# The first silus, middles and third products of an FFN moved into the attention block ahead of it, and products halved around the attention's last tiles

## The chip, the cores and the metric

The kernel runs on one core of a Trainium2 chip. The metric is the device time of one execution in microseconds. TensorE, VectorE (DVE), ScalarE (ACT), GpSimd (POOL) and SyncE (SP, which only issues transfers here) run their own instruction lists in order and wait for one another through semaphores. Times called "at 675.4" are microseconds from the start of the profiled span.

## The reference

The input x has 2 sequences of 512 tokens with 512 features. It is normalised over its features, goes through attention and, independently, through a gated FFN with quantised weights; the FFN's output goes through a silu, is multiplied with the attention's output, and x is added.

```python
xn = _layernorm(x, axis=-1)
s = _L0_attn_ref(xn, wq, wk, wv, wo)    # 32 query heads, 8 key/value heads of 128, rotary, causal, window 128
g = _silu(_L0_ffn_ref(xn, ...))
x = x + s * g

# the FFN: weights are (integers - zeros) * scales, in groups of 128 rows
gate = jax.nn.silu(jnp.dot(x, gate_proj))   # 512 -> 1792
up = jnp.dot(x, up_proj)                    # 512 -> 1792
return jnp.dot(gate * up, down_proj)        # 1792 -> 512
```

## The kernel before

Every matrix product is made of three matmul passes: each operand is split into a high part (ScalarE copies it, rounded) and a low part (the difference, mostly on GpSimd), and the passes are high by low, low by high and high by high (`three_passes`, L34). The normalised x stands transposed in SBUF, in both parts, for all 1024 tokens.

Attention (`attention_block`, L354) goes over 8 key/value heads (first and last written out, six in a loop), in each over 2 sequences, in each over 4 tiles of 128 queries. Per tile TensorE turns the probabilities (L558), makes the scores of the next tile, one or two projections of the unit to come, the output projection of the tile before (`project_out`, L574) and weighs the values (`weigh_values`, L565). Around it VectorE folds the mask, takes the maximum, inverts sums and multiplies turned probabilities with the mask into `kept` (L886); ScalarE makes the exponentials, normalises, and splits `kept` and the output tile; GpSimd makes the low parts of the probabilities (L770). VectorE makes the output tile's low part (`lo_of_o`, L894), for which the next `project_out` waits, and adds that projection into `y` (`add_y`, L899).

The FFN (`ffn_block`, L170) goes over 7 pairs of 128 of its 1792 inner features. A pair has 4 entries e = 0 to 3, in `ORDER` (L85): two feature blocks by two halves of the tokens. An entry has a gate product and an up product of 12 matmuls each (`gate_up`, L73), a silu of the gate (L265), a middle, that is silu times up (L315), and the middle's split (L270, L294). After the first two entries of the next pair come the down products of the pair before (`down`, L242), added up in `acc` on VectorE. The weights come in pieces of 128 x 512 numbers: three transfers per piece (integers, zeros, scales) into a ring of three slots (`load`, L125; a load waits until the piece three before it is split), a subtraction and a multiplication on VectorE (`dequantise`, L145), the high part on ScalarE (L160), the low part on GpSimd (L164). Pieces of a pair are counted by `at`: -2 and -1 are the first gate and up pieces, 0 and 1 the second, 2 the first down piece, 3 and 4 the next pair's first gate and up pieces, 5 the second down piece.

The two are separate blocks: at the end of one every engine waits until all have arrived. The order of the work is written out by hand. Four pieces (at -2 to 1) are already dequantised and split during the last unit of attention (`FFN_AT`, L493; `EARLY`, L96), and four products, gate and up of e = 0 and 1, stand there (L641 to L645): one in each of the last four tiles, in the place where projections stand otherwise. The FFN block therefore begins on TensorE with e = 2. On GpSimd it begins with four memsets of `acc` (L307), and VectorE's first middle waits for them (L344).

The lines that set what this text follows:

```python
for at in range(-2, EARLY):                                        # L526, SP, end of attention
    fw.load(sp, 0, at, *fw.piece(at), 0)
elif not ahead and j < QB - 1:                                     # L641, TensorE, last unit, tiles j = 0 to 2
    ffn_product(*((0, GATE), (0, UP), (1, GATE))[j])
project_out(g, b, j)
if not ahead and j == QB - 1:
    ffn_product(1, UP)
weigh_values(n, unit, b, j)
```

Of the kernel before, what the change touches and what calls it, by code (L numbers as in the profile page):

```python
# [9 lines left out]
ALU = mybir.AluOpType  # L10
# [30 lines left out]
class Shared:  # L41
# [6 lines left out]
    def __init__(self, nc, ctx):  # L48
# [8 lines left out]
        self.w_lo = sb("w_lo", [P, 6, KT, P], F32R)  # L57
        self.ps = ctx.enter_context(nc.psum_tensor("ps", [P, 8, 512], F32))
# [5 lines left out]
        self.gu_ready = sem("gu_ready")  # L64

# [7 lines left out]
    def gate_up(self, pe, e, kind):  # L73
# [3 lines left out]
        for k in range(KT):  # L77
            last = three_passes(pe, self.ps[:, 2 * (e % 2) + kind, :], (self.w_hi[:, s, k, :], self.w_lo[:, s, k, :]),
                                (self.xt_hi[:, k, cols], self.xt_lo[:, k, cols]), k == 0, k == KT - 1)
        last.then_inc(self.gu_ready, 1)  # L80
# [15 lines left out]
EARLY = 2  # L96
# [73 lines left out]
def ffn_block(nc, sh, fw, x, out):  # L170
# [4 lines left out]
    with ExitStack() as ctx:  # L175
        sb = lambda name, shape, dt=F32: ctx.enter_context(nc.sbuf_tensor(name, shape, dt))
        sem = lambda name: ctx.enter_context(nc.semaphore(name))
        sil = sb("sil", [P, 2, 512])
        mid = sb("mid", [P, 2, 512])
# [6 lines left out]
        silu_done = sem("silu_done")  # L186
        mid_done = sem("mid_done")
# [29 lines left out]
        def _(sp):  # L217
            def body(n, last):
                for e in range(4):
                    for at, kind, ii, ahead in pieces(n, last, e):  # L220
                        fw.load(sp, n, at, kind, ii, n + ahead if ahead else n)
# [8 lines left out]
        def _(pe):  # L230
# [22 lines left out]
            def body(n, last):  # L253
                for e in range(2 if first(n) else 0, 4):
# [9 lines left out]
        def _(act):  # L264
            def silu(n, e):  # L265
                act.wait_ge(gu_ready, n * 8 + (2 * e + 1))
                wait(act, mid_done, n * 4 + (e - 1))
                act.activation(sil[:, e % 2, :], ps[:, 2 * (e % 2) + GATE, :], ACT.Silu).then_inc(silu_done, 1)

# [8 lines left out]
            def body(n, last):  # L278
                for e in range(4):
# [3 lines left out]
                    silu(n, e)  # L283
# [30 lines left out]
        def _(dve):  # L314
            def middle(n, e):  # L315
                dve.wait_ge(gu_ready, n * 8 + (2 * e + 2))
                dve.wait_ge(silu_done, n * 4 + (e + 1))
                wait(dve, mid_split, n * 4 + (e - 1))
                dve.tensor_tensor(mid[:, e % 2, :], sil[:, e % 2, :], ps[:, 2 * (e % 2) + UP, :], ALU.mult).then_inc(mid_done, 1)

# [15 lines left out]
            def body(n, last):  # L336
                for e in range(4):
                    for at, _kind, _ii, _ahead in pieces(n, last, e):
                        fw.dequantise(dve, n, at)
                    middle(n, e)  # L340
# [3 lines left out]
            dve.wait_ge(acc_done, ZEROED)  # L344
# [9 lines left out]
def attention_block(nc, sh, fw, x, wq, wk, wv, wo, cos_in, sin_in, causal_in, keep_in, ident_in):  # L354
# [11 lines left out]
    with ExitStack() as ctx:  # L366
# [17 lines left out]
        cos = sb("cos", [P, SEQ])  # L384
        sin = sb("sin", [P, SEQ])
        kept = sb("kept", [P, 2, GQ * P])
# [106 lines left out]
        FFN_AT = {(0, 3): (-2,), (1, 0): (-1,), (1, 1): (0,), (1, 2): (1,)}  # L493
# [10 lines left out]
        def _(sp):  # L504
# [21 lines left out]
            for at in range(-2, EARLY):  # L526
                fw.load(sp, 0, at, *fw.piece(at), 0)

        @block.tensor
        def _(pe):  # L530
# [69 lines left out]
            def ffn_product(e, kind):  # L600

                if (e, kind) == (1, UP):

                    pe.wait_ge(kept_done, UNITS * (2 * QB - 1))
# [403 lines left out]
```

## Time and profile before

| | us |
|---|---|
| median of 3 runs (919.76 to 920.03) | 920.01 |
| the profiled execution | 920.5 |
| its span | 918.7 |
| TensorE busy | 879.1 (96%) |
| VectorE busy | 656.0 (71%) |
| GpSimd busy | 460.9 (50%) |
| ScalarE busy | 449.5 (49%) |

The span is what the profiler saw of the core's instructions; the execution's own time is 1.8 us longer. Busy time on TensorE counts matmuls that overlap as one; a restart after a hole carries the length of the hole and what ended it in brackets. Times on the other engines are those of single instructions.

### The profile page before, as it was taken

What the parts mean: (1) busy time and instruction counts of PE and PEld (TensorE: products, weight loads), DVE (VectorE), ACT (ScalarE), POOL (GpSimd) and SP (SyncE); (2) the same over time, 40 slices, a digit from 0 to 9 for tenths busy, and PEclk for the clock granted to TensorE, in tenths of its full rate; (3) what the DMA queues carried; (4) which work ended last, traced back from release to release, by engine and by line L of the source; (5) the groups of instructions that cost most, each with busy time, mean ns of one, the idle gap of its engine ahead of it and who ended that gap; (6) DMA issues with size and microseconds to landing.
All of it is one profiled execution on the core that took longest, in us unless ns stands there. A gap on an engine that the chain in (4) does not pass through costs nothing. (4 is left out here: it accounts for less than half of the span.)

```text
span 918.7 us, 14390 instructions
## 1 busy us (share of the span) xinstructions
PE 879.1 (96%) x4384; PEld 741.6 (81%) x4384; DVE 656.0 (71%) x1069; ACT 449.5 (49%) x1241; POOL 460.9 (50%) x358
## 2 busy tenths in 40 slices
PE   4779999999999999999999999999988999999996
PEld 3668888888888888888888888888766888888885
DVE  7867778687777877877777787778645656666656
ACT  3345565655556566555656656564633223223223
POOL 3344554555465555446455545644436435435436
PEclk9989999999999999999999999999999999999998
DMA  8010110101011011101101100112107565446442
GB/s 242 10 57 24 36 43 28 35 26 44 23 34 46 23 34 36 33 23 45 35 23 45 34 23 23 23 37 68 35 1 200 132 184 160 108 144 171 136 162 92
DMA packets 84443, 61.43 MB, mean 67 GB/s; under 512 B 3648, under 2 KB 71616, under 8 KB 84416
## 3 DMA queue, kind: packets, MB, share of 16 engines
q1 hardware_dynamic: 83696, 59.98, 22.9%
q10 hardware_dynamic: 720, 1.11, 0.3%
q8 instruction: 14, 0.23, 0.1%
q14 instruction: 13, 0.11, 0.0%
HBM read 58.98 MB, written 2.10 MB: 66 GB/s over the span
## 5 line engine op out<-in xcount | busy, mean ns | idle before, releaser
L36 PE MATMUL ps<-xt_hi,w_lo 128*128 128x512 f32 x608 | 239.6, 394 | 9.4 <-DVE work L867 3.8
L37 PE MATMUL ps<-xt_lo,w_hi 128*128 128x512 f32 x608 | 237.7, 391 | 0.0
L38 PE MATMUL ps<-xt_hi,w_hi 128*128 128x512 f32 x608 | 237.3, 390 | 0.0
L768 POOL TENSOR_TENSOR q_lo<-work,q_hi 128x512 fp32r<-128x512 f32 x64 | 82.8, 1293 | 173.7 <-ACT q_hi L659 173.7
L773 POOL TENSOR_TENSOR pt_lo<-kept,pt_hi 128x512 fp32r<-128x512 f32 x112 | 142.8, 1293 | 32.0 <-ACT pt_hi L680 32.0
L36 PEld LDWEIGHTS ps<-xt_hi,w_lo 128*128 128x128 f32 x608 | 114.8, 189 | 34.3 <-issue 9.5
L38 PEld LDWEIGHTS ps<-xt_hi,w_hi 128*128 128x128 f32 x608 | 114.4, 188 | 24.5
L37 PEld LDWEIGHTS ps<-xt_lo,w_hi 128*128 128x128 f32 x608 | 114.8, 189 | 21.3
L669 ACT ACTIVATE probs<-ps,neg_max 128x128 f32<-128x128 f32 x256 | 90.7, 366 | 58.2 <-DVE neg_max L880 58.2
L680 ACT ACTIVATE pt_hi<-kept 128x512 fp32r<-128x512 f32 x112 | 69.2, 633 | 67.7 <-DVE kept L890 67.7
L36 PE MATMUL ps<-wo_hi,o_lo 128*128 (+1 forms) x256 | 99.8, 390 | 2.5 <-issue 2.5
L38 PE MATMUL ps<-wo_hi,o_hi 128*128 (+1 forms) x256 | 99.6, 389 | 0.0
L37 PE MATMUL ps<-wo_lo,o_hi 128*128 (+1 forms) x256 | 99.6, 389 | 0.0
L675 ACT ACTIVATE probs<-probs,inv 128x128 f32<-128x128 f32 x256 | 81.6, 390 | 17.1 <-DVE inv L884 17.1
L167 POOL TENSOR_TENSOR w_lo<-work,w_hi 128x512 fp32r<-128x512 f32 x42 | 57.2, 1366 | 58.9 <-ACT w_hi L162 58.9
L659 ACT ACTIVATE q_hi<-work 128x512 fp32r<-128x512 f32 x64 | 40.5, 632 | 93.5 <-DVE work L867 93.5
L890 DVE TENSOR_TENSOR kept<-ps,keep_sb 128x512 f32<-128x512 f32 x112 | 72.6, 684 | 16.8 <-PE ps L562 16.8
L896 DVE TENSOR_TENSOR o_lo<-ps,o_hi 128x512 fp32r<-128x512 f32 x64 | 44.3, 692 | 53.8 <-ACT o_hi L684 53.8
L298 POOL TENSOR_TENSOR mid_lo<-mid,mid_hi 128x512 fp32r<-128x512 f32 x28 | 43.7, 1561 | 67.4 <-ACT mid_hi L276 67.4
L36 PE MATMUL ps<-k_hi,q_lo 128*128 128x256 f32 (+1 forms) x256 | 76.5, 299 | 0.0
L486 POOL TENSOR_TENSOR w_lo<-work,w_hi 128x512 fp32r<-128x512 f32 x48 | 61.6, 1292 | 24.9 <-ACT w_hi L481 24.9
L37 PE MATMUL ps<-k_lo,q_hi 128*128 128x256 f32 (+1 forms) x256 | 72.1, 282 | 0.0
(80 smaller groups left out, 1720.8 us busy)
## 6 DMA issues: line engine op xcount, KB each, us to landing
work<-L_attn_wq SPq DMA_DIRECT2D x32, 256.0 KB, 2.8
work<-L_attn_wo SPq DMA_DIRECT2D x32, 256.0 KB, 2.7
work<-L_ffn_gate_w SPq DMA_DIRECT2D x14, 256.0 KB, 3.8
work<-L_ffn_gate_z SPq DMA_DIRECT2D x14, 256.0 KB, 4.7
work<-L_ffn_gate_s SPq DMA_DIRECT2D x14, 256.0 KB, 5.7
work<-L_ffn_up_w SPq DMA_DIRECT2D x14, 256.0 KB, 4.1
work<-L_ffn_up_z SPq DMA_DIRECT2D x14, 256.0 KB, 4.6
work<-L_ffn_up_s SPq DMA_DIRECT2D x14, 256.0 KB, 4.9
```

The lines of the kernel that those rows point to most:

```text
L36: pe.matmul(out, stat[1], mov[0], start=first, stop=False)
L37: pe.matmul(out, stat[0], mov[1], start=False, stop=False)
L38: return pe.matmul(out, stat[0], mov[0], start=False, stop=last)
L167: pool.tensor_tensor(lo, self.sh.dq(at % Shared.DQ), hi.bitcast(F32), ALU.subtract).then_inc(self.sh.w_split, 1)
L486: pool.tensor_tensor(lo, raw[p % RING][:, :], hi.bitcast(F32), ALU.subtract).then_inc(w_split, 1)
L669: act.activation(probs[:, h, :], ps_score[:, h, 1, :], ACT.Exp, bias=neg_max[:, h:h + 1], accum_out=total[:, h:h + 1]).then_inc(exp_done, 1)
L675: act.activation(probs[:, h, :], probs[:, h, :], ACT.Copy, scale=inv[:, h:h + 1]).then_inc(probs_ready, 1)
L680: act.activation(pt_hi[:, w, :], kept[:, w, :], ACT.Copy).then_inc(pt_hi_done, 1)
L768: pool.tensor_tensor(lo, roped[:, (5 * b + i) % 2, :], hi.bitcast(F32), ALU.subtract).then_inc(rope_split, 1)
L773: pool.tensor_tensor(pt_lo[:, w, :], kept[:, w, :], pt_hi[:, w, :].bitcast(F32), ALU.subtract).then_inc(pt_split, 1)
L890: dve.tensor_tensor(kept[:, w, :].rearrange("p (h c) -> p h c", h=GQ), ps_pt.rearrange("p (h c) -> p h c", h=GQ), keep[:, w, :].unsqueeze( ...
L896: dve.tensor_tensor(o_lo[:, j % 2, :, :], ps_o.rearrange("p (h c) -> p h c", h=GQ), o_hi[:, j % 2, :, :].bitcast(F32), ALU.subtract).then_ ...
```

## The change

The FFN's silus now write into `tables`, the memory that holds the cosine and sine tables during attention, and its middles into `kept`; both belong to the shared tensors. The silu and the middle become methods of the shared object, and those of the entries 0 and 1 of the first pair stand at the end of the attention block. TensorE's second gate product and second up product are cut into halves (`ks`), which stand around the turn of the last tile's probabilities, and around the last weighing. The gate and up products of e = 2 follow the last output projection, ahead of the block's end. The first down piece (at 2) is dequantised and split in the last tile of attention, and SP issues the loads of pieces 2 to 4 at the end of its list for the attention block. VectorE's wait for the memsets stands behind the first pair.

```diff
+        self.tables = sb("tables", [P, 2, SEQ])
+        self.kept = sb("kept", [P, 2, GQ * P])
...
-    def gate_up(self, pe, e, kind):
+    def gate_up(self, pe, e, kind, ks=range(KT)):
...
+        if ks[-1] == KT - 1:
+            last.then_inc(self.gu_ready, 1)
+
+    def silu(self, act, n, e):
+        act.wait_ge(self.gu_ready, n * 8 + (2 * e + 1))
+        wait(act, self.mid_done, n * 4 + (e - 1))
+        act.activation(self.tables[:, e % 2, :], self.ps[:, 2 * (e % 2) + GATE, :], ACT.Silu).then_inc(self.silu_done, 1)
+
+    def middle(self, dve, n, e):
+        dve.wait_ge(self.gu_ready, n * 8 + (2 * e + 2))
+        dve.wait_ge(self.silu_done, n * 4 + (e + 1))
+        dve.tensor_tensor(self.kept[:, e % 2, :], self.tables[:, e % 2, :], self.ps[:, 2 * (e % 2) + UP, :],
+                          ALU.mult).then_inc(self.mid_done, 1)
...
-EARLY = 2
+EARLY = 3
+EARLY_LOADS = 5
+EARLY_PRODUCTS = 3
+EARLY_MIDDLES = 2
...
+                        if first(n) and at < EARLY_LOADS:
+                            continue
                         fw.load(sp, n, at, kind, ii, n + ahead if ahead else n)
...
-                for e in range(2 if first(n) else 0, 4):
+                for e in range(EARLY_PRODUCTS if first(n) else 0, 4):
                     gate_up(n, e)
...
-                    middle(n, e)
+                    if not first(n) or e >= EARLY_MIDDLES:
+                        wait(dve, mid_split, n * 4 + (e - 1))
+                        sh.middle(dve, n, e)
...
-            dve.wait_ge(acc_done, ZEROED)
+                if first(n):
+                    dve.wait_ge(acc_done, ZEROED)
...
-        FFN_AT = {(0, 3): (-2,), (1, 0): (-1,), (1, 1): (0,), (1, 2): (1,)}
+        FFN_AT = {(0, 3): (-2,), (1, 0): (-1,), (1, 1): (0,), (1, 2): (1,), (1, 3): (2,)}
...
-            for at in range(-2, EARLY):
-                fw.load(sp, 0, at, *fw.piece(at), 0)
+            for at in range(-2, 0):
+                fw.load(sp, 0, at, *FIRST[at + 2], 0)
+            for at, (kind, ii, pair) in enumerate(IN_BODY[:EARLY_LOADS]):
+                fw.load(sp, 0, at, kind, ii, pair)
...
+                    if (e, kind) == (2, GATE):
+                        pe.wait_ge(sh.silu_done, 1)
+                    if (e, kind) == (2, UP):
+                        pe.wait_ge(sh.mid_done, 1)
...
-                        elif not ahead and j < QB - 1:
-                            ffn_product(*((0, GATE), (0, UP), (1, GATE))[j])
+                        elif not ahead and j < QB - 2:
+                            ffn_product(0, (GATE, UP)[j])
+                        elif not ahead:
+
+                            ffn_product(1, GATE, range(2) if j < QB - 1 else range(2, KT))
                         project_out(g, b, j)
                         if not ahead and j == QB - 1:
-                            ffn_product(1, UP)
+                            ffn_product(1, UP, range(2))
                         weigh_values(n, unit, b, j)
+                        if not ahead and j == QB - 1:
+                            ffn_product(1, UP, range(2, KT))
...
             project_out(NKV - 1, 1, QB)
+            ffn_product(2, GATE)
+            ffn_product(2, UP)
...
-            act.activation(preload[:, 1:2], root[:, 0:1], ACT.Silu)
+            act.wait_ge(proj_drained, UNITS * PROJ)
+            for e in range(EARLY_MIDDLES):
+                sh.silu(act, 0, e)
...
+            dve.wait_ge(pt_split, UNITS * (2 * QB - 1))
+            for e in range(EARLY_MIDDLES):
+                sh.middle(dve, 0, e)
             add_y(NKV - 1, 1, QB)
```

Three places show how the instructions move; a row is a line of the program, the operation, what it writes and reads, and the semaphores it waits for. On TensorE, around the end of the attention block (the two branches), there stood ahead of it the last matmuls of the output projection (`wo` and `o`), and behind it the gate product of e = 2 (`xt` and `w`):

```order
L36 MATMUL ps<-wo_hi,o_lo 128x512
L37 MATMUL ps<-wo_lo,o_hi 128x512
L38 MATMUL ps<-wo_hi,o_hi 128x512
L366 UNCONDITIONAL_BRANCH
L229 UNCONDITIONAL_BRANCH [waits barrier_Pool_Activation_PE_DVE_SP_release]
L36 MATMUL ps<-xt_hi,w_lo 128x512 [waits silu_done,ffn_w_split]
```

Now the last matmuls of a product stand there, the up product of e = 2, and behind the end comes the gate product of e = 3:

```order
L36 MATMUL ps<-xt_hi,w_lo 128x512
L37 MATMUL ps<-xt_lo,w_hi 128x512
L38 MATMUL ps<-xt_hi,w_hi 128x512
L380 UNCONDITIONAL_BRANCH
L250 UNCONDITIONAL_BRANCH [waits barrier_Pool_Activation_PE_DVE_SP_release]
L36 MATMUL ps<-xt_hi,w_lo 128x512 [waits silu_done,ffn_w_split]
```

The wait for the block's end has moved behind two products of 12 matmuls each.

On VectorE, from the last tile of attention to the FFN's second entry, there stood (`y`: the output projection added, `o_lo`: the output tile's low part, `mid`: the middles, `work`: a weight piece dequantised):

```order
L890 TENSOR_TENSOR kept<-ps,keep_sb 128x512 [waits pt_ready]
L890 TENSOR_TENSOR kept<-ps,keep_sb 128x512
L910 TENSOR_TENSOR y<-ps,y 128x512 [waits y_ready]
L896 TENSOR_TENSOR o_lo<-ps,o_hi 128x512 [waits o_hi_done]
L910 TENSOR_TENSOR y<-ps,y 128x512 [waits y_ready]
L366 UNCONDITIONAL_BRANCH
L313 UNCONDITIONAL_BRANCH [waits barrier_Pool_Activation_PE_DVE_SP_release]
L319 TENSOR_TENSOR mid<-sil,ps 128x512 [waits silu_done,gu_ready,acc_done]
L319 TENSOR_TENSOR mid<-sil,ps 128x512 [waits silu_done,gu_ready]
L152 TENSOR_TENSOR work<-work 128x512 [waits ffn_w_split,ffn_raw_in1]
L154 TENSOR_TENSOR work<-work 128x512 [waits zero_off]
```

Now:

```order
L919 TENSOR_TENSOR kept<-ps,keep_sb 128x512
L173 TENSOR_TENSOR work<-work 128x512 [waits ffn_w_split,ffn_raw_in1,rope_split]
L175 TENSOR_TENSOR work<-work 128x512 [waits zero_off]
L939 TENSOR_TENSOR y<-ps,y 128x512 [waits y_ready]
L925 TENSOR_TENSOR o_lo<-ps,o_hi 128x512 [waits o_hi_done]
L96 TENSOR_TENSOR kept<-tables,ps 128x512 [waits silu_done,gu_ready,pt_split]
L96 TENSOR_TENSOR kept<-tables,ps 128x512 [waits silu_done,gu_ready]
L939 TENSOR_TENSOR y<-ps,y 128x512 [waits y_ready]
L380 UNCONDITIONAL_BRANCH
L330 UNCONDITIONAL_BRANCH [waits barrier_Pool_Activation_PE_DVE_SP_release]
L173 TENSOR_TENSOR work<-work 128x512 [waits ffn_w_split,ffn_raw_in2]
L175 TENSOR_TENSOR work<-work 128x512 [waits zero_off]
```

Right behind the mask's products the first down piece is dequantised, ahead of `o_lo`; both middles stand ahead of the block's end, and the first work behind it is the dequantisation of the next pair's gate piece.

On GpSimd, at the same place (`pt_lo`: the probabilities' low part, `w_lo`: a weight piece's, `mid_lo`: a middle's), there stood:

```order
L773 TENSOR_TENSOR pt_lo<-kept,pt_hi 128x512 [waits pt_hi_done] x2
L366 UNCONDITIONAL_BRANCH
L292 UNCONDITIONAL_BRANCH [waits barrier_Pool_Activation_PE_DVE_SP_gather]
L307 MEMSET ffn_acc 128x1024 x4
L298 TENSOR_TENSOR mid_lo<-mid,mid_hi 128x512 [waits mid_hi_done] x2
L167 TENSOR_TENSOR w_lo<-work,w_hi 128x512 [waits ffn_w_hi_done] x2
L298 TENSOR_TENSOR mid_lo<-mid,mid_hi 128x512 [waits mid_hi_done]
```

Now:

```order
L802 TENSOR_TENSOR pt_lo<-kept,pt_hi 128x512 [waits pt_hi_done] x2
L188 TENSOR_TENSOR w_lo<-work,w_hi 128x512 [waits ffn_w_hi_done]
L380 UNCONDITIONAL_BRANCH
L309 UNCONDITIONAL_BRANCH [waits barrier_Pool_Activation_PE_DVE_SP_gather]
L324 MEMSET ffn_acc 128x1024 x4
L315 TENSOR_TENSOR mid_lo<-kept,mid_hi 128x512 [waits mid_hi_done] x2
L188 TENSOR_TENSOR w_lo<-work,w_hi 128x512 [waits ffn_w_hi_done]
L315 TENSOR_TENSOR mid_lo<-kept,mid_hi 128x512 [waits mid_hi_done]
```

The first down piece's low part has moved ahead of the block's end; the memsets and the splits of the middles stay behind it, and behind them comes the low part of the next pair's gate weights.

## Rows read from the trace of the kernel before

**Rows 1.** The page's head and its busy times by engine (share of the span, instructions).

```profile
span 918.7 us, 14390 instructions
...
PE 879.1 (96%) x4384; PEld 741.6 (81%) x4384; DVE 656.0 (71%) x1069; ACT 449.5 (49%) x1241; POOL 460.9 (50%) x358
```

**Rows 2.** Windows: stretch, length; busy us (count) of PE, PEld, DVE, ACT, POOL; PEclk.

```profile
60.00:640.00 580.00, 580.00 (x3039) 495.79 (x3038) 446.55 (x775) 341.94 (x1017) 312.25 (x246) 1.00 0.12 34
...
675.00:709.24 34.24, 27.84 (x119) 21.34 (x118) 15.46 (x18) 10.96 (x18) 17.67 (x15) 1.00 0.45 118
...
709.24:905.00 195.76, 195.76 (x865) 162.07 (x864) 119.07 (x144) 49.87 (x85) 86.43 (x61) 1.00 0.51 143
```

**Rows 3.** Timeline of TensorE: start, us, line, operation, [hole before it, what ended it].

```profile
668.04 0.40 PE L36 MATMUL ps<-xt_hi,w_lo 128*128 128x512 f32 x1
...
674.88 0.60 PE L562 MATMUL ps<-ident_sb,probs 128*128 128x128 f32 x4
...
676.50 0.47 PE L36 MATMUL ps<-wo_hi,o_lo 128*128 128x512 f32 x1 [1.02 <-issue]
...
683.19 0.39 PE L38 MATMUL ps<-pt_hi,v_hi 128*128 128x512 f32 x1
...
685.04 0.47 PE L36 MATMUL ps<-wo_hi,o_lo 128*128 128x512 f32 x1 [1.46 <-issue]
...
689.82 0.47 PE L36 MATMUL ps<-xt_hi,w_lo 128*128 128x512 f32 x1 [1.78 <-ACT sil L268]
...
693.56 0.47 PE L36 MATMUL ps<-xt_hi,w_lo 128*128 128x512 f32 x1 [0.77 <-DVE mid L319]
...
703.06 0.49 PE L36 MATMUL ps<-xt_hi,w_lo 128*128 128x512 f32 x1 [1.06 <-POOL w_lo L167]
...
706.38 0.50 PE L36 MATMUL ps<-xt_hi,w_lo 128*128 128x512 f32 x1 [0.31 <-POOL w_lo L167]
...
709.24 0.40 PE L36 MATMUL ps<-w_hi,mid_lo 128*128 128x512 f32 x1
```

**Rows 4.** Timeline of ScalarE and VectorE around the last tiles' outputs and the block's end.

```profile
673.38 0.63 ACT L162 ACTIVATE w_hi<-work 128x512 fp32r<-128x512 f32 x1
...
675.71 0.69 DVE L896 TENSOR_TENSOR o_lo<-ps,o_hi 128x512 fp32r<-128x512 f32 x1 [1.30 <-ACT o_hi L684]
...
683.62 0.60 ACT L684 ACTIVATE o_hi<-ps 128x512 fp32r<-128x512 f32 x1 [5.36 <-PE ps L38]
...
684.23 1.28 ACT L761 ACT_TABLE_LOAD   x1
...
688.08 0.69 DVE L910 TENSOR_TENSOR y<-ps,y 128x512 f32<-128x512 f32 x1 [3.14 <-PE ps L38]
...
689.08 0.60 ACT L268 ACTIVATE sil<-ps 128x512 f32<-128x512 f32 x1 [3.35 <-PEq L366]
```

**Rows 5.** Timeline of GpSimd: two weight splits, the last probabilities, the memsets, the gate weights.

```profile
656.76 1.29 POOL L167 TENSOR_TENSOR w_lo<-work,w_hi 128x512 fp32r<-128x512 f32 x1 [3.12 <-ACT w_hi L162]
...
674.09 1.29 POOL L167 TENSOR_TENSOR w_lo<-work,w_hi 128x512 fp32r<-128x512 f32 x1 [2.50 <-ACT w_hi L162]
...
677.74 2.53 POOL L773 TENSOR_TENSOR pt_lo<-kept,pt_hi 128x512 fp32r<-128x512 f32 x2 [2.36 <-ACT pt_hi L680]
...
689.06 3.63 POOL L307 MEMSET ffn_acc<- 128x1024 f32 x4 [8.79 <-POOLq L366]
...
701.14 1.79 POOL L167 TENSOR_TENSOR w_lo<-work,w_hi 128x512 fp32r<-128x512 f32 x1 [2.02 <-ACT w_hi L162]
```

**Rows 6.** Timeline of VectorE: the dequantisation beside that split.

```profile
701.12 0.69 DVE L152 TENSOR_TENSOR work<-work 128x512 f32<-128x512 int32 x1
...
701.84 1.64 DVE L154 TENSOR_TENSOR work<-work 128x512 f32<-128x512 f32 x1
```

**Rows 7.** Timeline of SP's queue: its first transfer behind the block's end.

```profile
689.05 0.34 SPq L135 DMA_DIRECT2D work<-L_ffn_down_w  x1
```

**Rows 8.** Chain that ended last: start, us, what; the gate weights' scales behind the block's end.

```profile
691.41 6.47 DMA work<-L_ffn_gate_s
```

More of the change, by code:

```diff
@@ L64, in __init__ @@
         self.gu_ready = sem("gu_ready")
+        self.silu_done = sem("silu_done")
+        self.mid_done = sem("mid_done")
     def raw(self, s):
@@ L71, in dq @@
         return self.work[:, 3 * self.RING + q, :]
-    def gate_up(self, pe, e, kind):
+    def gate_up(self, pe, e, kind, ks=range(KT)):
         ii, hf = ORDER[e]
         s, cols = FfnWeights.slot_of(kind, ii), slice(hf * 512, (hf + 1) * 512)
-        for k in range(KT):
+        for k in ks:
             last = three_passes(pe, self.ps[:, 2 * (e % 2) + kind, :], (self.w_hi[:, s, k, :], self.w_lo[:, s, k, :]),
                                 (self.xt_hi[:, k, cols], self.xt_lo[:, k, cols]), k == 0, k == KT - 1)
-        last.then_inc(self.gu_ready, 1)
+        if ks[-1] == KT - 1:
[9 more added lines that the diff above has]
+                          ALU.mult).then_inc(self.mid_done, 1)
 GATE, UP, DOWN = 0, 1, 2
@@ L185, in ffn_block @@
         ps_down = ps[:, 4:8, :]
-        silu_done = sem("silu_done")
-        mid_done = sem("mid_done")
+        silu_done, mid_done = sh.silu_done, sh.mid_done
         mid_hi_done = sem("mid_hi_done")
@@ L264, in _ @@
         def _(act):
[L265 to L268, printed above, removed]
             def hi_of_mid(n, e):
@@ L282, in body @@
                         fw.hi(act, n, at, kind, ii)
-                    silu(n, e)
+                    if not first(n) or e >= EARLY_MIDDLES:
+                        sh.silu(act, n, e)
                     for at, kind, ii, _ahead in split[1:]:
@@ L314, in _ @@
         def _(dve):
[L315 to L319, printed above, removed]
             def accumulate(after, t):
@@ L339, in body @@
                         fw.dequantise(dve, n, at)
-                    middle(n, e)
+                    if not first(n) or e >= EARLY_MIDDLES:
+                        wait(dve, mid_split, n * 4 + (e - 1))
+                        sh.middle(dve, n, e)
                     if e < 2 and not first(n):
@@ L383, in attention_block @@
         wo_lo = sb("wo_lo", [P, 2 * GQ * HID], F32R)
-        cos = sb("cos", [P, SEQ])
-        sin = sb("sin", [P, SEQ])
-        kept = sb("kept", [P, 2, GQ * P])
+        cos, sin = sh.tables[:, 0, :], sh.tables[:, 1, :]
+        kept = sh.kept
         causal = sb("causal_sb", [P, P])
@@ L598, in turn_x, with ffn_product @@
                     last.then_inc(turned, 1)
-            def ffn_product(e, kind):
-                if (e, kind) == (1, UP):
-                    pe.wait_ge(kept_done, UNITS * (2 * QB - 1))
-                pe.wait_ge(sh.w_split, kind + 1)
-                if (e, kind) == (0, GATE):
-                    pe.wait_ge(proj_drained, UNITS * PROJ)
-                sh.gate_up(pe, e, kind)
+            def ffn_product(e, kind, ks=range(KT)):
+                if ks[0] == 0:
+                    pe.wait_ge(sh.w_split, fw.index(0, kind if ORDER[e][0] else kind - 2) + 1)
+                    if (e, kind) == (0, GATE):
+                        pe.wait_ge(proj_drained, UNITS * PROJ)
+                    if (e, kind) == (1, UP):
+                        pe.wait_ge(kept_done, UNITS * (2 * QB - 1))
+                    if (e, kind) == (2, GATE):
+                        pe.wait_ge(sh.silu_done, 1)
+                    if (e, kind) == (2, UP):
+                        pe.wait_ge(sh.mid_done, 1)
+                sh.gate_up(pe, e, kind, ks)
             pe.wait_ge(ident_ld, 16)
```

3 lines of the change are left out of this document (1 added, 2 removed).

## The prediction

> **What bounds the kernel now.** The page first: TensorE is busy 879.1 of 918.7 us, 96% of the span, so the time is TensorE's work plus the holes in it [rows 1]. The windows then say where the holes are. From 60 to 640 us and from 709.24 to 905 us TensorE is busy every microsecond, at a granted clock of 1.00; from 675 to 709.24 us, where the attention block ends and the FFN block begins, it is busy 27.84 of 34.24 us [rows 2]. So every other engine matters only for what it makes TensorE wait in that seam. The timeline of TensorE names the holes by its restarts [rows 3]: 1.02 us (676.50), 1.46 (685.04), 1.78 (689.82), 0.77 (693.56), 1.06 (703.06) and 0.31 (706.38), 6.40 us together. What ends each, and what fills or keeps it, is the whole question; behind 709.24 nothing waits, so what is won by then arrives at the end, and what is given back before then is lost.
>
> **The change part by part.** I name a product by its number and kind: third gate is the gate product with e=2. A product is twelve matmuls; where TensorE never waits it makes 865 in 195.76 us [rows 2], 0.226 each, so a product takes 2.72 us and a half 1.36.
>
> *Products halved.* The second gate product, at 668.04 [rows 3], gives its second half to the place behind the last turn of probabilities. The rest of its tile is then through 1.36 us sooner: that turn starts at 673.52 instead of 674.88. It takes at most the 0.60 us of its row, the half 1.36, so TensorE reaches the out-projection by 675.5. That waits for the low part of the output tile, which stood at 675.71 and let TensorE go at 676.50, 0.79 later [rows 3, 4]. It can't move the full 1.36, since ScalarE splits an FFN weight from 673.38 to 674.01 [rows 4]; the split of the output starts there at 674.0, the DVE part 0.64 later, the out-projection may start at 675.4. The hole of 1.02 us closes; gain 1.1.
> In the last tile a half of the second up product stands ahead of the weighing and a half behind it. Weighing needs the probabilities' low parts from GpSimd, 677.74 to 680.27 before [rows 5], 1.1 sooner now, that is to 679.1. But VectorE now dequantises the first down piece right beside them (no max is left in this tile to keep it apart), and rows show what that costs: at 701.12 a subtraction of 0.69 us began on VectorE, the GpSimd operation of 701.14 took 1.79 us instead of the usual 1.27 (2.53 for two, same rows), and the multiplication behind it, 1.64 [rows 5, 6]. Two collisions put the second low part at 680.2. TensorE arrives at it at 680.3 (675.4; the out-projection 2.86, a dozen behind a hole like 706.38 to 709.24; the half 1.36; the first three weighings 0.68), so next to nothing is lost. The last weighing starts at 680.8; from there to the next out-projection it was 1.85 us (683.19 to 685.04), of which the half fills 1.36. The last out-projection starts at 682.65, was 685.04: gain 2.4 so far.
>
> *Third products ahead of the block's end.* They follow that out-projection, 2.86 later, at 685.5. They wait for the first silu and the first middle. ScalarE: output split 681.2 to 681.8, table load 1.28, two silus of 0.60 [rows 4], to 684.3; VectorE's middles, 0.69 each like its other operations on one PSUM operand, end at 684.45 and 685.2. Neither is late: the covers are 1.8 us (gate) and 3.8 us (up). If the cover went, TensorE would wait the rest. The holes of 1.78 and 0.77 us were these waits and go. The third up product is issued to 691.0 (two dozens, 5.45); before it was 696.3 (693.56 and 2.72), so 5.3 us are won here.
>
> *The block's end.* What ends last there is no longer VectorE's addition (688.08 to 688.77, after which all engines began at 689.05, 0.28 later [rows 4, 5, 7]) but TensorE's own last matmul, at 691.1 with the 0.39 us of its row. So the others enter at 691.4: 2.3 us later than before. This is the price of the change. TensorE does its fourth products from 691.5 to 697.0.
>
> *The next gate weights.* Before, their path was the load: issued up to 691.41 behind the down piece's of 689.05, 6.47 us to landing, then VectorE, ScalarE, and GpSimd at 701.14 [rows 5, 7, 8]. The loads of pieces 2 to 4 now stand in the attention block, each issued when the piece three before it is split; the piece split at 656.76 to 658.05 frees the slot of the first of them, that at 674.09 to 675.4 the last's [rows 5]. Against 6.47 us they are in before they are wanted at 676.4 and 691.4. Behind the block's end SP issues only the last down piece, three DMAs instead of nine (0.34 us the issue of one [rows 7]); it lands by 699 at 6.47 us, and is wanted at 699.8, when the dequantisation ahead of it in VectorE's order is through.
> What is late next is GpSimd. Its order is: four memsets, two splits of middles, then the weight. Before, the memsets ran 689.06 to 692.69 [rows 5] and its splits waited for middles; now the middles are ready and the queue is solid: 691.4, memsets to 695.0, splits to 697.55, the weight's low part to 698.85. VectorE can't start its next dequantisation before the first split lets its middle go (696.3 to 697.0); that dequantisation then meets the weight's split, once, for 0.5 us (1.79 against 1.29): 699.2. TensorE has been idle since 697.0 and starts at 699.35, where it was 703.06: **3.7 us** won. From there on the sequence of before repeats (up weights 3.32 us later, 706.38 to 703.06, and the down products 2.86 behind these, 709.24 to 706.38): SP, VectorE and GpSimd all have their starts shifted by the same 3.7. So 1.6 of the 5.3 go back to the later entry and GpSimd's queue.
>
> Unknown is the first dequantisation of the FFN block, now at 691.4 beside the memsets: no row shows a memset beside a VectorE operation on two SBUF operands. From below: nothing, the 3.63 us of the memsets alone, which the change neither shortens nor lengthens. From above: two collisions like that of 701.14, 0.6 each, 1.2. I take nothing, as in the row both sides read two operands and a memset reads none. The Trainium skill, "SBUF — State Buffer", section "Who interferes with whom", says that a VectorE instruction with two SBUF inputs contends with a GpSimd instruction that reads SBUF, not with one that only writes; the collisions of 701.14 agree, the memset case no run here shows. By that rule the sum stays at 3.7; by its contrary it is 2.5.
>
> The sum: 920.5 us of the profiled execution (the span 918.7, and 1.8 around it) less 3.7 is 916.8; the median of the runs is 0.5 below the profiled one, 920.01, so I say **916.3**. Ends: all collisions absent at the weight (0.5) and the 0.31 wait of 706.38 gone, 4.5, that is 915.5; both splits and the memsets stretched (0.5, 0.5, 1.2), 1.5, that is 918.5.
>
> **Rivals.**
> *GpSimd's queue is slower than I count.* The memsets collide: 1.2 us later, 2.5 won, 917.5. For it: collisions are common in this block; against: what is read differs. If the splits are stretched as well, 1.5 won, 918.5, which is within 0.2% of before (1.84 us; about what can be told from no change here). VectorE idles while the splits run, which is against.
> *GpSimd isn't in the way.* If TensorE didn't wait at 697.0 at all, 4.8 us (696.3 of before to 691.5 now) are won, with the 0.31 us also 5.1: 914.9. It needs GpSimd through at 696.9, 2.3 us sooner than its own operations sum to; only a later entry of TensorE into the block would look like that.
> *Slower: the down piece stands in the way.* In the last tile its dequantisation is in VectorE's order ahead of the output's low part, for which the last out-projection waits. If its data came late, each microsecond would be one of the end. It is through at 679.0 and the output split is ready at 681.8, so it decides from 2.8 us of lateness; to end 0.2% slower it has to be 2.8 + 3.7 + 1.84, 8.4 us late: 921.9. The load goes out at 658.05 and is wanted at 676.4, 18 us for 6.47; that is strongly against.
>
> **How the numbers follow.** Forecast, with its 0.5 us to either side, 0.66. Memsets collide 0.15. Everything stretched 0.08. GpSimd not in the way 0.06. Down piece late 0.05. Faster by over 0.2%: 0.66, 0.15 and 0.06, 0.87; within 0.2%: 0.08; slower 0.05. The range leaves out the last case, most of the one before it and part of the stretched one: 915.0 to 918.2.
>
> **What would show it.** In the profile after: the restarts of 676.50 and 685.04 come at about 675.4 and 682.7 with holes under 0.3 us; no wait on the first silu or middle; the third products ahead of the block's end; the other engines starting at about 691.4 with GpSimd's memsets at 3.6 us together and the weight's low part ending at about 699.2; one hole of some 2.3 us on TensorE behind the fourth up product, released by that GpSimd operation; then none to the end beyond the 0.3 at the up weights. I am wrong if the memsets stretch, if the low parts of the probabilities hold the weighing by more than 0.3 us, if TensorE waits for a load or a middle at the seam, or if new waits come up behind 709.

## The result and the profile after

The changed kernel takes 916.64 us, the median of 6 runs (915.0 to 917.41), against 919.92 for the kernel before, the median of 6 beside them. The medians lie 3.3 us apart; the ratio of the runs is 0.9962, with a 95% interval of 0.9952 to 0.9972, which is 3.5 us (2.6 to 4.4). The forecast of 916.3 lies 0.3 below the median. The profiled execution took 917.41 us, with a span of 915.6; it is the slowest of the six, so its own difference from the profiled execution before (918.7 against 915.6 in span, 3.1) is a little smaller than that of the medians.

The page of the changed kernel, its head and the busy times, which answer to [rows 1]:

```profile
span 915.6 us, 14375 instructions
...
PE 881.3 (96%) x4384; PEld 744.1 (81%) x4384; DVE 658.6 (72%) x1069; ACT 449.2 (49%) x1240; POOL 462.7 (51%) x358
```

TensorE's busy time rose by 2.2 us with the same 4384 matmuls. Of that, 1.5 us stand in the first 62 us (37.95 before, 39.44 now, 173 matmuls in each), in which the change moves no instruction; other matmuls ran slowly there in one execution than in the other. Another 0.8 stand between 648 us and the first down product (54.25 before, 55.09 now). The windows of the changed kernel show that stretch (columns as in [rows 2]; PEclk stands third from the end):

```profile
675.00:705.00 30.00, 27.37 (x111) 21.52 (x110) 15.53 (x18) 10.09 (x16) 17.48 (x15) 0.94 0.28 83
705.00:901.00 196.00, 196.00 (x866) 162.34 (x866) 120.41 (x143) 49.53 (x84) 87.07 (x61) 1.00 0.50 143
697.00:700.00 3.00, 1.01 (x3) 0.83 (x4) 2.96 (x3) 0.90 (x3) 3.00 (x3) 0.84 0.00 0
700.00:703.00 3.00, 3.00 (x10) 2.37 (x9) 2.97 (x3) 0.74 (x3) 2.23 (x2) 0.59 0.73 199
703.00:706.00 3.00, 3.00 (x15) 2.47 (x14) 1.13 (x2) 1.04 (x2) 2.48 (x2) 1.00 0.56 153
```

From 705 us on TensorE is busy every microsecond, as before from 709.24. But from 700 to 703 the granted clock is 0.59, and 10 matmuls fill three microseconds that hold some 13 otherwise. The timeline of TensorE in the same kernel shows the seam from its first restart (columns as in [rows 3]):

```profile
648.19 1.21 PE L577 MATMUL ps<-ident_sb,probs 128*128 128x128 f32 x4 [0.89 <-ACT probs L702]
...
675.22 0.44 PE L36 MATMUL ps<-wo_hi,o_lo 128*128 128x512 f32 x1
...
682.35 0.47 PE L36 MATMUL ps<-wo_hi,o_lo 128*128 128x512 f32 x1
...
685.16 0.39 PE L36 MATMUL ps<-xt_hi,w_lo 128*128 128x512 f32 x1
...
690.37 0.39 PE L38 MATMUL ps<-xt_hi,w_hi 128*128 128x512 f32 x1
691.24 0.47 PE L36 MATMUL ps<-xt_hi,w_lo 128*128 128x512 f32 x1 [0.48 <-PEq L380]
...
696.55 0.39 PE L38 MATMUL ps<-xt_hi,w_hi 128*128 128x512 f32 x1
698.99 0.77 PE L36 MATMUL ps<-xt_hi,w_lo 128*128 128x512 f32 x1 [2.05 <-POOL w_lo L188]
699.55 0.63 PE L37 MATMUL ps<-xt_lo,w_hi 128*128 128x512 f32 x1
699.98 0.63 PE L38 MATMUL ps<-xt_hi,w_hi 128*128 128x512 f32 x1
...
701.68 0.63 PE L36 MATMUL ps<-xt_hi,w_lo 128*128 128x512 f32 x1
...
702.50 0.40 PE L38 MATMUL ps<-xt_hi,w_hi 128*128 128x512 f32 x1
...
703.43 0.40 PE L36 MATMUL ps<-xt_hi,w_lo 128*128 128x512 f32 x1
...
706.17 0.39 PE L36 MATMUL ps<-w_hi,mid_lo 128*128 128x512 f32 x1
```

The five holes between 676 and 704 us of [rows 3] have become two: 0.48 us at the block's end and 2.05 behind the fourth products; the sixth, 0.31 us at the up weights, is gone as well. The matmuls that follow the longer one start 0.43 us apart, 0.23 from 702.50 on: they run at the lower of the clock's two levels, 1.2 GHz, after TensorE had stood still for 2.05 us. What lies ahead of the seam differs between executions (the changed kernel reached the restart at 648.19 here and at 646.90 in a second profile below), so the seam is measured from the restart at 648 us to the first down product: 709.24 less 648.32 is 60.92 us before, 706.17 less 648.19 is 57.98 now, 2.94 won.

The other engines of the changed kernel, around the last tiles and behind the block's end (they answer to [rows 4 to 7]):

```profile
676.92 1.66 DVE L175 TENSOR_TENSOR work<-work 128x512 f32<-128x512 f32 x1
...
685.36 0.69 DVE L939 TENSOR_TENSOR y<-ps,y 128x512 f32<-128x512 f32 x1 [0.50 <-PE ps L38]
691.15 0.69 DVE L173 TENSOR_TENSOR work<-work 128x512 f32<-128x512 int32 x1 [5.11 <-PEq L380]
691.88 0.69 DVE L175 TENSOR_TENSOR work<-work 128x512 f32<-128x512 f32 x1
...
682.84 1.09 ACT L91 ACTIVATE tables<-ps 128x512 f32<-128x512 f32 x2
...
676.43 3.31 POOL L802 TENSOR_TENSOR pt_lo<-kept,pt_hi 128x512 fp32r<-128x512 f32 x2 [1.17 <-ACT pt_hi L707]
...
691.05 3.64 POOL L324 MEMSET ffn_acc<- 128x1024 f32 x4 [10.06 <-POOLq L380]
694.65 2.54 POOL L315 TENSOR_TENSOR mid_lo<-kept,mid_hi 128x512 fp32r<-128x512 f32 x2
697.15 1.71 POOL L188 TENSOR_TENSOR w_lo<-work,w_hi 128x512 fp32r<-128x512 f32 x1
```

Here GpSimd's solid queue is to be seen: from 691.05, when the block's end lets it go, memsets, two splits and the gate weights' low part follow each other without a gap to 698.86, and TensorE starts 0.13 later.

### The profile page after: what moved, and what is told of

It is laid out like the page before. It is cut to its first block and busy times, and to the rows that moved or that the text cites. A ratio compares the mean times of both kernels' runs of the same rounds, so it can differ in the third digit from the quotient of the medians.

```text
span 915.6 us, 14375 instructions
## 1 busy us (share of the span) xinstructions
PE 881.3 (96%) x4384; PEld 744.1 (81%) x4384; DVE 658.6 (72%) x1069; ACT 449.2 (49%) x1240; POOL 462.7 (51%) x358
## 5 line engine op out<-in xcount | busy, mean ns | idle before, releaser
L315 POOL TENSOR_TENSOR mid_lo<-kept,mid_hi 128x512 fp32r<-128x512 f32 x28 | 44.5, 1590 | 65.0 <-ACT mid_hi L292 65.0
L38 PE MATMUL ps<-k_hi,q_hi 128*128 128x256 f32 (+1 forms) x256 | 72.2, 282 | 0.0
```

Of the source, the lines that this page charges most:

```text
L38: return pe.matmul(out, stat[0], mov[0], start=False, stop=last)
L315: pool.tensor_tensor(mid_lo[:, ii, cols], mid[:, e % 2, :], mid_hi[:, ii, cols].bitcast(F32), ALU.subtract).then_inc(mid_split, 1)
```

## The experiments

The theory behind them: the change wins in the attention block and gives part back in two ways, by the 2.05 us hole that GpSimd's queue makes behind the late block's end, and by the matmuls at half pace (0.43 us apart instead of 0.23) behind this hole. The rivals were that the clock is the chief loss, and that the forecast's sum simply fits because two of its parts err in opposite directions. All edits are to the changed kernel, but for that of the halves alone. "Seam" is the stretch from the restart near 648 us to the first down product in each run's own profile, and "half pace" says what the matmuls behind that hole showed there.

| kernel | ratio to before (95%) | seam, us | hole ahead of the next gate weights, us | half pace |
|---|---|---|---|---|
| before | 1 | 60.92 | 1.06 | no |
| the change | 0.9962 (0.9952 to 0.9972) | 57.98 | 2.05 | yes |
| the change again | 0.9962 (0.9948 to 0.9975) | 57.01 | 2.02 | no |
| memsets later | 0.9948 (0.9934 to 0.9962) | 55.46 | none | no |
| third products behind the end | 0.9939 (0.9926 to 0.9953) | 54.83 | none | no |
| hole filled | 0.9964 (0.9950 to 0.9977) | 57.00 | filled | no |
| no halves | 0.9997 (0.9988 to 1.0006) | 60.56 | 2.03 | yes |
| halves alone | 0.9969 (0.9957 to 0.9981) | 57.92 | 0.63 | no |
| loads behind the end | 0.9996 (0.9987 to 1.0005) | 61.44 | 4.46 | yes |
| gate product alone early | 0.9928 (0.9915 to 0.9941) | 54.30 | none | no |
| gate product alone, again | 0.9929 (0.9915 to 0.9943) | 54.30 | none | no |
| gate product alone, memsets later | 0.9929 (0.9916 to 0.9941) | 54.08 | none | no |
| down piece behind the end | 0.9984 (0.9975 to 0.9993) | 59.33 | 2.82 | yes |

**GpSimd's memsets behind the gate weights.** The four memsets leave the head of GpSimd's queue and stand in the last quarter of the first pass:

```diff
 over_pairs, GpSimd's body:
+    if first(n) and e == 3:
+        for t in range(0, TT, TT // ZEROED):
+            pool.memset(acc[:, t:t + TT // ZEROED, :], 0.0)
-for t in range(0, TT, TT // ZEROED):
-    pool.memset(acc[:, t:t + TT // ZEROED, :], 0.0)
```

> The changed kernel with one edit: GpSimd's four memsets stand behind the weight splits of the first pair instead of ahead of everything. Queue theory (the hole of 2.05 us behind the fourth products is GpSimd's own order: memsets 3.64, two splits 2.54, then the gate weights' low part): the low part ends 3.1 to 3.6 us sooner, near 695.3, ahead of TensorE's arrival at 696.8; the hole is gone, no matmul behind it is slow, and the time falls from 916.6 by 2.2 for the hole and about 1.1 for the slow matmuls, to 913.3 to 914. Rival, the weights' own path (load, VectorE, ScalarE) is late and the memsets only fill the time: the hole stays at 1.5 us or more and the time at 916 to 917.

914.81 us, 0.8 above the top of what was expected. The timelines of TensorE and GpSimd in this kernel:

```profile
700.43 0.50 PE L36 MATMUL ps<-xt_hi,w_lo 128*128 128x512 f32 x1 [1.12 <-POOL w_lo L188]
...
691.41 3.01 POOL L315 TENSOR_TENSOR mid_lo<-kept,mid_hi 128x512 fp32r<-128x512 f32 x2 [10.80 <-ACT mid_hi L292]
694.37 1.29 POOL L188 TENSOR_TENSOR w_lo<-work,w_hi 128x512 fp32r<-128x512 f32 x1
```

The gate weights are through at 695.66 and the hole ahead of them is gone, and with it the half pace. It is GpSimd's queue, then, that held TensorE. Part of the gain comes back as a wait of 1.12 us at the up weights, and without the memsets ahead of them the splits of the middles fall beside the dequantisation (3.01 us for two instead of 2.54). So it wins 2.5 us of the seam (57.98 less 55.46), less than the hole and the half pace together.

**The third products behind the block's end.** `EARLY_PRODUCTS = 2`, and the two calls of the third products at the end of the attention block are taken out; the silus and middles stay.

> The changed kernel with the gate and up products of e = 2 back behind the block's end; all else of the change stays. Queue theory: the block ends 4.7 us sooner (the last addition of VectorE, near 686.1, ends it), GpSimd's queue starts then and is through with the gate weights near 694.5, while TensorE has four products to do and arrives near 697.4: no hole there, no slow matmuls, one hole of about 1.2 us at the block's end; 913.5 to 914.2, faster than the whole change. Rival, that the third products ahead of the block's end are what wins: the time rises to 918 or more, with waits on the first silu or middle behind the block's end.

914.32 us, 2.3 below the change as first measured and 0.1 above the expected range. TensorE's and GpSimd's timelines:

```profile
686.97 0.47 PE L36 MATMUL ps<-xt_hi,w_lo 128*128 128x512 f32 x1 [1.24 <-PEq L380]
...
686.75 3.64 POOL L324 MEMSET ffn_acc<- 128x1024 f32 x4 [5.39 <-POOLq L380]
...
692.84 1.30 POOL L188 TENSOR_TENSOR w_lo<-work,w_hi 128x512 fp32r<-128x512 f32 x1
```

Counted from the restart near 648 us, TensorE starts behind the block's end 4.7 us sooner (38.39 against 43.05); GpSimd's same queue is through at 694.14, and TensorE has 48 matmuls to do from 686.97, to some 697.9 at 0.227 each. It pays 1.24 us at the block's end instead of 0.48, and nothing else.

**The hole filled.** Nine matmuls whose result nobody reads stand behind the fourth products, so that TensorE doesn't stand still there.

```diff
+if first(n) and e == 3:
+    for _ in range(9):
+        pe.matmul(ps[:, 4, :], sh.xt_hi[:, 0, 0:P], sh.xt_hi[:, 0, 0:512], start=True, stop=True)
```

> The changed kernel with nine matmuls added that compute nothing used, behind the fourth up product of the first pair, where TensorE stood idle for 2.05 us. Idle theory of the slow matmuls (eight rows of 0.63 us instead of 0.39 behind that hole, at a granted clock of 0.59): they follow from the idle stretch; with it filled, the matmuls behind it are at 0.39 and 1.00 and the time is 0.8 to 1.1 us below the changed kernel's, 915.5 to 915.9, though work was added. Rival, the slowness comes from what runs beside it there (transfers, the other engines): the rows of 0.63 stay and the time is unchanged or 0.3 longer.

916.19 us, which can't be told from the change, and lies between what the two theories expected. The half pace is gone in its profile and the seam is 57.00, 0.98 shorter than the change's 57.98. But the medians don't show that microsecond, and the next run says why this comparison can't.

**The change again.** The changed kernel as it is, once more.

> The changed kernel as it is, once more, beside the next two on one chip. Queue theory, with the slow matmuls behind the hole as the smaller part: 915.5 to 917.4, the hole of 2.0 us released by GpSimd's low part of the gate weights, and eight to ten rows of 0.63 us behind it. If the idle theory of the slow rows is wrong in that they come and go with the chip, a profile here may have none; then the time is about 1 us lower.

916.26 us, as expected; the slow rows that were expected are absent. TensorE in this second profile of the same program:

```profile
697.70 0.49 PE L36 MATMUL ps<-xt_hi,w_lo 128*128 128x512 f32 x1 [2.02 <-POOL w_lo L188]
698.03 0.39 PE L37 MATMUL ps<-xt_lo,w_hi 128*128 128x512 f32 x1
...
701.02 0.50 PE L36 MATMUL ps<-xt_hi,w_lo 128*128 128x512 f32 x1 [0.31 <-POOL w_lo L188]
```

The hole is the same within 0.03 us, but the matmuls behind it run at the full clock, and the 0.31 us at the up weights stands as before the change. From the restart behind the hole to the down products it takes 6.21 us (703.91 less 697.70) against 7.18 at half pace (706.17 less 698.99). That prices the half pace at 0.97 us, and the seam agrees (57.98 less 57.01). So it comes in some executions of one program and not in others. How often isn't known: of the timed executions only the clock's mean is known, and that doesn't tell (0.992 in the profile with half pace at the seam, 0.989 in the one without). The rival that the clock is the chief loss falls with this: the hole is 2.0 us in both profiles, the half pace 0.97 in one of them.

**No halves.** The second products stand whole where they stood before the change.

> The changed kernel with the second gate and second up product whole again, at the places of before. By the sum of the prediction the halves are worth 2.4 us up to the last out-projection and everything behind it shifts by as much, since the block's end is TensorE's own: 918.8 to 919.2. Rival, the halves' gain is swallowed by GpSimd's queue at the seam (TensorE waits there anyway): 916.6 to 917.2, with the hole behind the fourth products shorter by what the holes of the last tiles are longer.

919.53 us, 0.3 above the expected range: the whole gain is gone. TensorE in this kernel:

```profile
684.60 0.47 PE L36 MATMUL ps<-wo_hi,o_lo 128*128 128x512 f32 x1 [1.46 <-issue]
...
701.28 0.49 PE L36 MATMUL ps<-xt_hi,w_lo 128*128 128x512 f32 x1 [2.03 <-POOL w_lo L188]
701.85 0.63 PE L38 MATMUL ps<-xt_hi,w_hi 128*128 128x512 f32 x1
```

The holes that the halves close are back, the hole that GpSimd makes has its old length, and the half pace is there again.

**Halves alone.** The kernel before, with the two products halved and nothing else of the change.

> The kernel before with one part of the change: the second gate and second up product in halves around the last turn and the last weighing. By the sum, everything behind the last out-projection shifts by 2.4 us, the path through the block's end and the first loads included: 917.3 to 917.7. By the run without halves (2.9 slower than the whole change) 917.0. Rival, that the halves win only together with the rest, since the loads behind the block's end set the pace at the seam of the kernel before: those loads wait for the block's end and shift along, so this would need another fixed point; the time would be above 919.

917.03 us. What TensorE waits for from 640 to 720 us in this kernel (engine, line, what was waited for; total us, times, longest):

```profile
PE ps L36 <- ACT sil L269: 1.8, 1, 1.8
PE ps L36 <- POOL w_lo L168: 1.3, 3, 0.6
PE ps L563 <- ACT probs L680: 0.9, 1, 0.9
PE ps L36 <- DVE mid L320: 0.8, 1, 0.8
```

The waits for the silu and the middle are those of before, and yet the seam is 57.92, as short as that of the whole change. The rest of the change, which closes these two, wins nothing on top of the halves that the medians can show (0.9969 and 0.9962, with intervals that overlap), and 0.9 us of the seam where the half pace is absent (57.92 less 57.01).

**Loads behind the block's end** (`EARLY_LOADS = 3`) and **the down piece behind it** (`EARLY = 2`, without its place in the last tile):

> The changed kernel with the loads of the next pair's first gate and up pieces (at 3 and 4) back behind the block's end; the first down piece and all else stay early. By the sum the loads are the path as soon as they are late: issued from 691.0, landing near 697.5 to 698, then VectorE 1.4 to 2.4, ScalarE 0.6, GpSimd 1.3 to 1.7: the gate weights' low part ends at 701 to 702.5 instead of 698.9, and TensorE's hole grows from 2.05 to 4 to 5.5 us: 918.8 to 920.2. Rival, GpSimd's queue alone sets the hole: 916.4 to 917, hole as in the changed kernel.

> The changed kernel with the first down piece's dequantisation and split back behind the block's end; its load and the two behind it stay early. Queue theory: GpSimd has one more operation ahead of the gate weights (1.3, with a collision 1.7), so the hole grows from 2.05 to 3.4 to 3.8 us, and the second down piece's load, which waits for that split, goes out near 697.5 instead of 691.0, so its low part comes near 707.5 and the first down products start some 1.4 later than in the changed kernel: 917.8 to 918.6. Rival, that this piece was on no path: 916 to 917.

919.98 and 918.7 us. The first came as expected; in the second the hole is shorter than the 3.4 to 3.8 us expected. TensorE's restart in the first of them, then in the second:

```profile
701.15 0.79 PE L36 MATMUL ps<-xt_hi,w_lo 128*128 128x512 f32 x1 [4.46 <-POOL w_lo L188]
```

```profile
698.25 0.49 PE L36 MATMUL ps<-xt_hi,w_lo 128*128 128x512 f32 x1 [2.82 <-POOL w_lo L188]
```

With the third products ahead of the end both parts are needed: without either, the gate weights are ready later still and the hole grows. Whether a kernel that keeps the third products behind the end, or only one of them ahead, needs these parts was not tried.

**The gate product alone ahead of the end.** Of the third products only the gate's stays in the attention block, the up product goes back behind its end. In a second kernel the memsets also stand later, as in the first experiment.

```diff
 EARLY_PRODUCTS = 2
 FFN block, gate_up(n, e):
+    if first(n) and (e, kind) == (2, GATE):
+        continue
 end of the attention block:
-    ffn_product(2, UP)
```

> The changed kernel with only the gate product of e = 2 ahead of the block's end, the up product behind it. Queue theory: TensorE ends the block near 688.2 and GpSimd enters at 688.5, 2.5 sooner than in the changed kernel and 1.8 later than with both products back; the hole at the block's end is 0.5 us instead of 1.2, and the gate weights (through near 696.3) meet TensorE (near 696.9) without a hole. The up weights, which came 11.9 us behind GpSimd's entry with both products back, are wanted 11.1 behind it: a hole of 0.3 to 0.9 there. 913.8 to 914.5, the same as with both back. Rival, that nothing but the block's end is left to win: 913.5 or less, no hole at the up weights.

> As the run with the gate product of e = 2 alone ahead of the block's end, and GpSimd's memsets behind the weight splits of the first pair. Queue theory: with the memsets away from the front the first split, the middle behind it on VectorE and so the up weights come 2 to 3 us sooner than wanted; the only holes left at the seam are the 0.5 us at the block's end and the 0.3 us of the last out-projection: 913.2 to 913.8, the fastest of these. Rival, that collisions of VectorE's dequantisation with the splits at the block's start eat what the memsets leave (they met no reads, the splits do): a hole of 0.5 to 1.2 us at the up weights and 914 to 914.8.

> The kernel with the gate product of e = 2 alone ahead of the block's end, once more, beside the changed kernel on one chip. Queue theory: no hole over 0.6 us from 650 us on but for the 0.9 us of 648, no slow rows; 913.2 to 914.2 and 2.0 to 3.2 us below the changed kernel of the same call. Rival, that its lead came from the chip it ran on: within 1 us of it.

913.66, 913.76 and 913.67 us; the last, on one chip with the change repeated, is 2.6 us below it and 6.5 below the kernel before. The first lies just below its range and has no hole at the up weights, as its rival said. TensorE and GpSimd with the gate product alone:

```profile
687.38 0.47 PE L36 MATMUL ps<-xt_hi,w_lo 128*128 128x512 f32 x1 [0.48 <-PEq L382]
...
698.48 0.50 PE L36 MATMUL ps<-xt_hi,w_lo 128*128 128x512 f32 x1
...
687.19 3.64 POOL L326 MEMSET ffn_acc<- 128x1024 f32 x4 [7.36 <-POOLq L382]
...
693.28 1.74 POOL L188 TENSOR_TENSOR w_lo<-work,w_hi 128x512 fp32r<-128x512 f32 x1
```

GpSimd's queue has its old length (687.19 to 695.02, 7.8 us), but TensorE now has 36 matmuls for that time, 8.2 us, where the change leaves it 24, 5.4. Nothing waits for the gate weights. From the kernel with both third products behind the end (914.32) it can't be told by the medians, whose intervals overlap; its seam is 0.53 us shorter. Moving the memsets as well gains nothing further: there was no hole left for it to close. The expectation that it would be the fastest of all did not come true.

## Why the prediction was right, and where it was not

*Halves: right.* The out-projection was to start at 675.4 and the last one at 682.65; they did at 675.22 and 682.35. From the restart at 648 us the first is 1.15 us sooner than before (27.03 against 28.18; predicted 1.1) and the last 2.56 (34.16 against 36.72; predicted 2.4). Both collisions came: GpSimd's two low parts took 3.31 us instead of 2.53, through at 679.74, VectorE's multiplication beside them 1.66 instead of 0.69, and TensorE didn't wait for either.

*Third products: right.* First at 685.16 (685.5), without a hole. The two silus ended at 683.93; no wait for a silu or a middle is left.

*The block's end and GpSimd's queue: right.* VectorE's addition, at 685.36, no longer sets the end; the others entered at 691.05 (691.4) and the queue was solid. The memsets took 3.64 us beside VectorE operations on two SBUF operands, which kept their 0.69: the unknown that the sum took as nothing was nothing. The rule of the Trainium skill that the prediction weighed there ("SBUF — State Buffer", section "Who interferes with whom": a VectorE instruction with two SBUF inputs doesn't contend with a GpSimd instruction that only writes) is borne out by these rows. The gate weights' split met one dequantisation and took 1.71, ending at 698.86 (699.2). The hole was 2.05 (2.3).

*The 3.7 us at that restart: right.* From 648 us it came 3.94 sooner than before (50.80 against 54.74). One addition of the prediction slipped there: 698.85 and the 0.5 of the collision are 699.35 and not 699.2, so its own terms gave 3.6.

*"From there on the sequence of before repeats": this step missed.* In the profiled execution the first matmuls behind the hole ran at half pace, so the stretch from that restart to the down products took 7.18 us instead of 6.18, and 2.94 us were won instead of 3.94. The prediction took 0.226 us a matmul as given on both sides of a hole and put no term for the clock into its sum. In the seam of the trace before, the clock did stand at 1.00 behind holes up to 1.78 us. But the first 60 us of that trace, which [rows 2] leave out, have longer holes, of 3.56 us (restart at 36.43) and 6.03 (52.80), and behind both the matmuls run at half pace, at a granted clock of 0.65 and 0.50. In the kernel before, the two windows and the rows behind the first of these holes:

```profile
35.00:38.00 3.00, 1.57 (x4) 1.31 (x5) 2.87 (x5) 0.63 (x1) 0.97 (x1) 0.65 0.03 8
50.00:55.00 5.00, 2.20 (x9) 1.87 (x10) 1.27 (x3) 3.27 (x14) 1.73 (x2) 0.50 0.26 76
...
36.43 0.77 PE L36 MATMUL ps<-xt_hi,w_lo 128*128 128x512 f32 x1 [3.56 <-DVE work L867]
37.00 0.63 PE L37 MATMUL ps<-xt_lo,w_hi 128*128 128x512 f32 x1
```

So the trace before showed the price, and the hole that the prediction counted on, 2.3 us, lay between a length with full pace behind it (1.78) and one with half pace (3.56): that should have been a bound of the sum. At the seam the half pace was seen behind holes of 2.03, 2.05, 2.82 and 4.46 us, and not behind one of 2.02 or any shorter one. That is no limit between 2.02 and 2.03, and the length alone doesn't decide: near the start of their profiles the run with the memsets later ran at full pace behind a hole of 3.56 us (restart at 34.87), and the changed kernel behind one of 2.72 (41.60) and one of 2.16:

```profile
35.29 0.47 PE L36 MATMUL ps<-xt_hi,w_lo 128*128 128x512 f32 x1 [2.16 <-DVE work L896]
35.60 0.39 PE L37 MATMUL ps<-xt_lo,w_hi 128*128 128x512 f32 x1
```

The net price is less than the slowdown of the dozen. With half pace the up product starts 4.44 us behind the gate product, 3.32 in the second profile, where 0.31 of it is the wait for the up weights: 1.12 more; the up product itself then took 2.74 instead of 2.89, without that restart. In the second profile the step held: 6.21 us where before it was 6.18, and 60.92 less 57.01, 3.91, are won. The median's 3.3 us lie between the 2.94 with half pace and the 3.91 without, as they would if some of the six timed executions had it and some not; that isn't shown, and what decides it from one execution to the next stays open. If it is so, the closeness of the forecast (3.7) to the median owes something to luck. The Trainium skill, "TensorE: Matmul & The Clock Gate", section "Wait — 56ns, not 53.3ns?", gives 426.7 ns from start to start for 512 columns at the lower level and 215.7 at the upper one. The rows here agree with the first (0.43) and show 0.227 for the second, which is what counts in this kernel's sums.

*The rivals.* None of the three came: GpSimd's memsets and middles' splits weren't stretched, GpSimd was in the way, and the down piece was in time. That the sum only fits by errors that cancel holds for its last step alone: up to the restart behind the hole each time was met within 0.5 us and 0.24 us more were won than forecast, and the half pace behind it, where it comes, gives 0.97 back. What the prediction didn't ask is whether the third products ahead of the end were worth having: it named the later entry as "the price of the change" and counted 1.6 us given back of the 5.3 won, without noting that the waits they closed could be closed by the early silus and middles alone. The second experiment shows this: without the two products the seam is 3.15 us shorter than with them, 2.18 where the half pace is absent.

## What to carry to other kernels

The end of a block is a point at which every engine's queue starts anew, and work that TensorE takes ahead of it delays all those queues while using up the work that would have covered them. Such work should be counted on both sides: with none, one or two products moved ahead of the end the queue behind it took 7.4 to 7.8 us on GpSimd, so TensorE had to keep at least that much behind the end, and one product moved (36 matmuls left, 8.2 us) was right where two (24 left, 5.4 us) were one too many. A hole that a change leaves or makes needs a price for the clock behind it as a bound of the forecast, and the trace before is to be read for that from its start: here the rows with the lower clock stood in the first 60 us, far from the seam.

## What the runs showed of the hardware that was not expected

A wait of 2.05 us on TensorE was followed by matmuls 0.43 us apart instead of 0.227 for some eight rows, at a granted clock of 0.59 in the window; the same program with a wait of 2.02 us ran on at 1.00. What TensorE did ahead of the wait was the same in both: uninterrupted products since the block's end. The lower clock doesn't always start at the restart either: behind the waits of 2.03 us (no halves) and 2.82 us (down piece behind the end) two and five matmuls started at the usual pace before the first gap of over 0.4 us. In the first profile of the changed kernel the matmuls behind a wait of only 1.41 us, at 15.38, started 0.43 us apart, though the granted clock of the window from 15 to 20 us reads 1.00; ahead of that wait TensorE had stood still for its first 10.23 us and then turned x. The kernel before, after 11.43 us and the same wait, ran at full pace there.

The block's end itself cost TensorE 0.48 us where TensorE ended last (the change, and the gate product alone) and 1.24 us where VectorE's last addition did (third products behind the end).
